# Moving the copies of transposed probabilities, a reciprocal and a convolution tap from VectorE to ScalarE

## The edit

The first bank of each transposed pair (`aTA`, `xTA`) and the bank `fT` are no longer copied by VectorE. ScalarE copies both banks of a pair with one instruction, and `fT` alone; the pairs join `PAIRED` and are freed together. For this the three transposed blocks of a head of the causal attention share a bank, and `attn0_o` reads `pT` in that layout. In `mlstm_o` the reciprocal and the addition of 1e-6 on VectorE become a logarithm (with the 1e-6 as its bias) and an exponential of the negated value on ScalarE, with VectorE waiting for them between two of its own operations. The last tap of Mamba's convolution, with the bias, is computed by ScalarE from PSUM ahead of the copy of `xi`. `ORDER` is a new interleaving of the same stages (its first lines are shown).

```diff
--- before.py
+++ after.py
@@ -93,25 +93,25 @@
          + ["xattn_out", "xattn_ln", "moe_gate", "moe_rank", "moe_pick", "moe_qkv", "moe_s0", "moe_s1", "moe_t0",
             "moe_s2", "moe_t1", "moe_s3", "moe_o0", "moe_t2", "moe_t3", "moe_o1", "moe_out", "moe_y", "moe_ln"])
 
-PAIRED = ("aSA", "mKA", "xSA", "fSA")
-WITH = {"mKB": "mKA"}
+PAIRED = ("aSA", "aTA", "mKA", "xSA", "xTA", "fSA")
+WITH = {"aTB": "aTA", "mKB": "mKA", "xTB": "xTA"}
 
 ORDER = """
-    mamba_x xattn_x attn0_x mamba_xi mamba_z attn0_q mamba_conv xattn_q xattn_c mamba_bc mamba_dt mamba_sp attn0_k
-    xattn_kv attn0_s0 attn0_s1 xattn_s0 xattn_s1 attn0_t0 xattn_s2 xattn_t0 attn0_s2 attn0_s3 attn0_t1 xattn_s3
-    xattn_t1 attn0_t2 xattn_t2 xattn_t3 mamba_m0 attn0_t3 mamba_m1 mamba_u0 mamba_u1 attn0_v mlstm_c attn0_s4
-    attn0_s5 mamba_c0 mamba_c1 mamba_m2 mamba_m3 mamba_u2 xattn_o0 mamba_s0 mamba_s1 attn0_o0 attn0_t4 attn0_t5
...
+    mamba_x attn0_x mamba_xi xattn_x mamba_z xattn_c mamba_conv attn0_q mamba_bc xattn_q mamba_dt mamba_sp attn0_k
+    xattn_kv attn0_s0 xattn_s0 xattn_s1 xattn_s2 xattn_t0 attn0_s1 attn0_s2 attn0_t0 attn0_s3 mamba_m0 mamba_m1
+    attn0_t1 mamba_u0 attn0_t2 mamba_u1 attn0_t3 xattn_t1 attn0_v attn0_s4 xattn_s3 attn0_s5 mamba_c0 mamba_c1
+    mamba_m2 mamba_s0 mamba_s1 mamba_m3 mamba_u2 mamba_u3 attn0_t4 xattn_t2 attn0_o0 xattn_t3 xattn_s4 xattn_s5
...
 """.split()
 assert sorted(ORDER) == sorted(FIRST + SECOND + THIRD)
 
@@ -451,18 +451,13 @@
                         elif s.startswith("attn0_t"):
                             p = int(s[7:])
                             ring.taken(pe, f"aSB{p}")
-                            A = ring.open(pe, f"aTA{p}")
                             src = pr[:, p % 2, :]
-                            for h in range(2):
-                                pe.transpose(A[:, h * T:h * T + P], src[:, h * P:(h + 1) * P], ident[:, :])
-                                last = pe.transpose(A[:, h * T + P:(h + 1) * T], src[:, T + h * T:T + h * T + P],
-                                                    ident[:, :])
-                            last.then_inc(ring.full(f"aTA{p}"), 1)
-                            Bk = ring.open(pe, f"aTB{p}")
-                            for h in range(2):
-                                last = pe.transpose(Bk[:, h * P:(h + 1) * P],
-                                                    src[:, T + h * T + P:T + (h + 1) * T], ident[:, :])
-                            last.then_inc(ring.full(f"aTB{p}"), 1)
+                            for h, n in enumerate(("aTA", "aTB")):
+                                bk = ring.open(pe, f"{n}{p}")
+                                pe.transpose(bk[:, 0:P], src[:, h * P:(h + 1) * P], ident[:, :])
+                                pe.transpose(bk[:, P:T], src[:, T + h * T:T + h * T + P], ident[:, :])
+                                pe.transpose(bk[:, T:T + P], src[:, T + h * T + P:T + (h + 1) * T], ident[:, :])\
+                                    .then_inc(ring.full(f"{n}{p}"), 1)
                         elif s.startswith("attn0_o") and s != "attn0_out":
                             j = int(s[7:])
                             if j == 0:
@@ -474,8 +469,8 @@
                                 for k in range(2):
                                     for i in range(4):
                                         sl, h = (2 * j + i // 2) % 4, i % 2
-                                        rhs = pT[:, sl, h * T:(h + 1) * T] if k == 0 else \
-                                            pT[:, sl, 512 + h * P:512 + (h + 1) * P]
+                                        rhs = pT[:, sl, 384 * h:384 * h + T] if k == 0 else \
+                                            pT[:, sl, 384 * h + T:384 * (h + 1)]
                                         c = 256 * ones + (P if k else 0)
                                         lh = onesv[:, :] if ones else v0[:, k, 128 * j + 32 * i:128 * j + 32 * i + 32]
                                         last = mm(bk[32 * i:32 * i + 32, c:256 * ones + T], lh, rhs,
@@ -877,7 +872,9 @@
                             p = int(s[7:])
                             if p >= 4:
                                 ring.made(act, f"aO{(p - 4) // 2}")
-                            copy_out(f"aTB{p}", pT[:, p % 4, 512:768])
+                            pair = ring.both(act, f"aTA{p}", f"aTB{p}")
+                            A(pT[:, p % 4, :].rearrange("p (h n) -> p h n", h=2), pair[:, :, 0:384], ACT.Copy)\
+                                .then_inc(ring.free(f"aTA{p}"), 1)
                         elif s.startswith("attn0_o") and s != "attn0_out":
                             j = int(s[7:])
                             if j >= 2:
@@ -911,6 +908,12 @@
                                   bias=acol[:, 0, 2 * q + h:2 * q + h + 1])
                                 A(d[:, 384 * h + T:384 * (h + 1)], bk[:, T:T + P], ACT.Exp,
                                   bias=acol[:, 1, 2 * q + h:2 * q + h + 1]).then_inc(ring.free(f"{n}{q}"), 1)
+                        elif s.startswith("mlstm_o"):
+                            j = int(s[7:])
+                            r = rinv[:, j, :]
+                            act.wait_ge(sig("norm_ready"), j + 1)
+                            link(A(r, r, ACT.Ln, bias=epsc[:, 1:2]))
+                            A(r, r, ACT.Exp, scale=-1.0).then_inc(sig("norm_inverse"), 1)
                         elif s == "mlstm_mean":
                             ring.taken(act, "mean")
                             A(hsq, hcT, ACT.Square).then_inc(sig("hsq_ready"), 1)
@@ -958,6 +961,10 @@
                             copy_out("x3T", mT)
                         elif s == "mamba_xi":
                             for i in range(2):
+                                bk = ring.made(act, f"xi{i}")
+                                for ct in (2 * i, 2 * i + 1):
+                                    A(cvF[:, ct, :], bk[:, ct % 2 * T:(ct % 2 + 1) * T], ACT.Identity,
+                                      scale=W["convw"][:, ct, KC - 1:KC], bias=W["convb"][:, ct:ct + 1])
                                 copy_out(f"xi{i}", xp[:, 2 * i:2 * i + 2, KC - 1:])
                         elif s == "mamba_z":
                             for i in range(2):
@@ -1022,9 +1029,9 @@
                             g, qt = u // 2, u % 2
                             if u >= 4:
                                 ring.made(act, "xO0")
-                            bk = ring.made(act, f"xTB{u}")
-                            A(xpT[:, g % 2, 1, :, qt * P:(qt + 1) * P], bk[:, :].rearrange("p (m q) -> p m q", m=4),
-                              ACT.Copy).then_inc(ring.free(f"xTB{u}"), 1)
+                            pair = ring.both(act, f"xTA{u}", f"xTB{u}")
+                            A(xpT[:, g % 2, :, :, qt * P:(qt + 1) * P], pair.rearrange("p k (m q) -> p k m q", m=4),
+                              ACT.Copy).then_inc(ring.free(f"xTA{u}"), 1)
                         elif s.startswith("xattn_o") and s != "xattn_out":
                             j = int(s[7:])
                             inverse(f"xO{j}", T, xri[j])
@@ -1057,6 +1064,11 @@
                                     last = A(xpr[:, g % 2, (m0 + m) * P:(m0 + m + 1) * P], bk[:, m * P:(m + 1) * P],
                                              ACT.Exp, bias=xnm[:, g % 2, m0 + m:m0 + m + 1])
                                 last.then_inc(ring.free(f"{n}{g}"), 1)
+                        elif s.startswith("moe_t"):
+                            g = int(s[5:])
+                            bk = ring.made(act, f"fT{g}")
+                            A(fpT[:, g, :, :], bk[:, :].rearrange("p (m q) -> p m q", m=4), ACT.Copy)\
+                                .then_inc(ring.free(f"fT{g}"), 1)
                         elif s.startswith("moe_o") and s != "moe_out":
                             j = int(s[5:])
                             inverse(f"fO{j}", CAP, fri[j])
@@ -1142,12 +1154,6 @@
                             dve.tensor_reduce(m[:, 0:2], pair[:, :, 0:T], AX.X, ALU.max, negate=True)
                             dve.tensor_reduce(m[:, 2:4], pair[:, :, T:T + P], AX.X, ALU.max, negate=True)\
                                 .then_inc(sig("attn0_max"), 1)
-                        elif s.startswith("attn0_t"):
-                            p = int(s[7:])
-                            if p >= 4:
-                                ring.made(dve, f"aO{(p - 4) // 2}")
-                            bk = ring.made(dve, f"aTA{p}")
-                            dve.tensor_copy(pT[:, p % 4, 0:512], bk[:, :]).then_inc(ring.free(f"aTA{p}"), 1)
                         elif s.startswith("attn0_o") and s != "attn0_out":
                             j = int(s[7:])
                             weighted(f"aO{j}", T, rinv[:, j % 2, :], oT[:, j, :])
@@ -1193,9 +1199,8 @@
                             ring.taken(dve, "ebc")
                             r = rinv[:, j, :]
```

(39 more changed lines are left out.)

## The program it belongs to

```python
def _L0_attn_ref(x, wq, wk, wv, wo):                  # 16 heads of 32, causal, softmax over 256 keys
    scores = jnp.einsum('bhqd,bhkd->bhqk', q, k) * SCALE
    attn = jax.nn.softmax(scores, axis=-1)             # causal mask before it
    out = jnp.einsum('bhqk,bhkd->bhqd', attn, v)
    return out.transpose(0, 2, 1, 3).reshape(b, s, QKV) @ wo.T
...
def _mlstm_parallel_stabilized(q, k, v, igate_preact, fgate_preact):   # 8 heads of 32
    C = qk * D
    normalizer = jnp.maximum(jnp.abs(jnp.sum(C, axis=-1, keepdims=True)), jnp.exp(-max_log_D))
    C_norm = C / (normalizer + EPS)                    # EPS = 1e-06
    return jnp.einsum('bhst,bhtd->bhsd', C_norm, v)
...
def _mamba_forward(...):
    xt = jnp.pad(jnp.transpose(xi, (0, 2, 1)), ((0, 0), (0, 0), (D_CONV - 1, 0)))
    xc = lax.conv_general_dilated(xt, conv_w[:, None, :], window_strides=(1,), padding='VALID', feature_group_count=D_INNER, dimension_numbers=('NCH', 'OIH', 'NCH'))
    xc = _silu(xc + conv_b[None, :, None])             # D_CONV = 4 taps, D_INNER = 512
    ...
    h = dA * h + dBx                                   # a scan over 256 steps, 16 states a channel
    y_t = jnp.sum(h * C_t[:, None, :], axis=-1)
...
x = _layernorm(x + _L0_attn_ref(x, ...), axis=-1)      # causal attention
x = _layernorm(x + _L0_xattn_ref(x, ctx_1024, ctx_1024, ...), axis=-1)   # mLSTM
x = _layernorm(x + _L0_ffn_ref(x, ...), axis=-1)       # 16 columns, one chosen for each token
x = _layernorm(x + _L1_attn_ref(x, ...), axis=-1)      # Mamba
x = _layernorm(x + _L1_xattn_ref(ctx_1024, ctx_1024, x, mask_1x1xSxS2_ik0, ...), axis=-1)   # 16 heads of 16
x = _layernorm(x + _L1_ffn_ref(x, ...), axis=-1)       # half of the tokens chosen, attention among them
return x
```

## Baseline

| | before |
|---|---|
| median of three executions | 7050.86 us (7035.72 to 7061.73) |
| profiled execution, its time | 7055.1 us |
| its span | 7053.4 us |
| granted TensorE clock, mean | 0.834 |
| TensorE (PE) busy | 5565.6 us, 79% of the span |
| VectorE (DVE) busy | 5248.9 us, 74% |
| ScalarE (ACT) busy | 3563.8 us, 51% |
| GpSimd (POOL) busy | 273.2 us, 4% |

### Its profile

The page is one execution under the profiler, slowest core; times in us unless marked ns, Lnnn a source line. Parts: engine busy times, 40 slices in busy tenths (PEclk is TensorE's granted clock), DMA queues, the critical chain, the costliest instruction groups (busy, mean ns, idle before and its releaser), DMA issues.

```text
span 7053.4 us, 106774 instructions
## 1 busy us (share of the span) xinstructions
PE 5565.6 (79%) x40130; PEld 3835.2 (54%) x40130; DVE 5248.9 (74%) x8234; ACT 3563.8 (51%) x8903; POOL 273.2 (4%) x239
## 2 busy tenths in 40 slices
PE   5688787888778887778887788887788887788865
PEld 3455555555555555555555555555555555555543
DVE  2677778777778777788777787777887777877776
ACT  2455554555455555545555455555555555454543
POOL 0000000000000000000000000000000000000000
PEclk7688888888888888888888888888888888888877
DMA  1111111111101111111111111111111111111110
GB/s 59 51 52 40 48 42 43 50 47 43 48 33 50 53 42 48 41 41 50 53 37 49 38 44 53 47 43 46 38 46 53 43 49 41 39 50 53 37 49 15
DMA packets 132078, 318.29 MB, mean 45 GB/s; under 512 B 12577, under 2 KB 80313, under 8 KB 123217
## 3 DMA queue, kind: packets, MB, share of 16 engines
q1 hardware_dynamic: 131536, 310.76, 13.4%
HBM read 267.69 MB, written 42.99 MB: 44 GB/s over the span
## 4 chain that ended last, share of the span: by engine, by line
DMA 29%; DVE 26%; PE 25%; issue 8%; ACT 7%; SPq 3%; POOL 2%; DVEq 0%; ACTq 0%
DMA x<-in_x 18%; DMA second<-dx_rows 6%; PE bank L406 5%; DMA dx_rows<-second 4%; DVE second L1322 3%; DVE second L1310 3%; PE bank L674 3%; DVE second L1317 3%; SPq L1639 2%; DVE first L1198 2%; PE bank L446 2%; POOL first L1500 1%; PE ybank L640 1%; PE bank L481 1%; PE bank L397 1%
## 5 line engine op out<-in xcount | busy, mean ns | idle before, releaser
L1317 DVE TENSOR_TENSOR_SCAN second<-second 128x1024 f32<-128x1024 f32 x512 | 1177.5, 2321 | 2.9 <-ACT second L988 2.8
L988 ACT ACTIVATE second<-second,anew 128x255 f32<-128x255 f32 x2048 | 856.3, 501 | 60.4 <-DMA second<-dt_rows 51.4
L1310 DVE TENSOR_TENSOR second<-second 128x1024 f32<-128x1024 f32 x512 | 617.9, 1218 | 331.5 <-DMA second<-dx_rows 242.0
L1322 DVE TENSOR_TENSOR second<-second 128x1024 f32<-128x1024 f32 x512 | 628.2, 1252 | 0.0
L1017 ACT ACTIVATE third<-bank,xnm 128x256 f32<-128x256 f32 x1024 | 397.5, 478 | 289.2 <-DVE xnm L1366 288.0
L640 PE MATMUL ybank<-second,sumi 128*32 128x256 f32 x4096 | 372.4, 458 | 169.7 <-DVE second L1322 169.3
L873 ACT ACTIVATE first<-bank,nmx 128x256 f32<-128x256 f32 x512 | 245.9, 480 | 500.0 <-DVE nmx L1143 497.4
L1366 DVE TENSOR_REDUCE xnm<-bank 128x4 f32<-128x1024 f32 x256 | 309.9, 1221 | 106.9 <-PE bank L674 106.3
L397 PE MATMUL bank<-ident,x 128*128 128x128 f32 x640 | 130.2, 365 | 314.9 <-issue 218.4
L674 PE MATMUL bank<-third 32*128 32x256 f32 x2048 | 343.1, 459 | 0.0
L1286 DVE TENSOR_SCALAR second<-second,convw,convb 128x256 f32<-128x256 f32 x128 | 44.2, 409 | 370.5 <-ACT second L834 370.5
(11 more groups left out here) (292 smaller groups left out, 12542.1 us busy)
## 6 DMA issues: line engine op xcount, KB each, us to landing
second<-dt_rows SPq DMA_DIRECT2D x128, 512.0 KB
second<-dx_rows SPq DMA_DIRECT2D x128, 512.0 KB
first<-in_wproj SPq DMA_DIRECT2D x32, 1024.0 KB, 4.9
first<-in_wcols SPq DMA_DIRECT2D x32, 1024.0 KB, 4.8
second<-bc_rows SPq DMA_DIRECT2D x256, 128.0 KB, 3.0
dt_rows<-second SPq DMA_DIRECT2D x128, 128.0 KB
dx_rows<-second SPq DMA_DIRECT2D x128, 128.0 KB
x<-in_x SPq DMA_DIRECT2D x33, 256.0 KB, 2.8
```

The costliest lines, as they stand in the source:

```text
L988: last = A(dA[u % 2][:, g, 1:T], dtR[ct % 2][:, g, 1:T], ACT.Exp, scale=anew[:, 4 * ct + g, ng:ng + 1])
L1310: TTn(hs[u % 2], dxR[ct % 2], brep[:, ng, :].unsqueeze(1).to_broadcast([P, 4, T]), ALU.mult).then_inc(sig("dBx_ready"), 1)
L1317: dve.tensor_tensor_scan(flat, dA[u % 2].rearrange("p g t -> p (g t)"), flat, 0.0, ALU.mult, ALU.add).then_inc(sig("scanned"), 1)
L1322: TTn(hs[u % 2], hs[u % 2], crep[:, u % NP, :].unsqueeze(1).to_broadcast([P, 4, T]), ALU.mult).then_inc(sig("hc_ready"), 1)
```

## Measured

Run time went down by 4.0%.

The changed kernel takes 6769.47 us (median of four executions, 6768.17 to 6772.2), the kernel before 7051.32 us (median of four, 7035.72 to 7061.73). The ratio is 0.9603, 95% interval 0.9584 to 0.9621: 282 us or 4.0% faster.

The account below looks back on a forecast made before the run. VectorE, 90% busy in the last 155 us of a 215.0 us round, was taken as the bound. Gains of 10 and 2 us make a round 203 us; thirty rounds give 360, other stages 15: 7055 - 375 = 6680 us, range 6500 to 6880.

Parts of the forecast that it names:

- The second part runs at VectorE's pace, so work removed there is time: Last 155 us of a round: VectorE, busy 139.7 us or 90%, sets the pace; 19.3 us a round leave it.
- Of 17.7 us in the second part, 2 come back and I keep 10 of 15.7: Second part: 17.7 us removed from VectorE, about 2 lost waiting for logarithm and exponential, 10 of the remaining 15.7 counted.
- The discount of 5.7 us: Second part: the part of 15.7 us not counted, for TensorE nearing its limit and copies queuing behind exponentials on ScalarE.
- ScalarE stays off the critical path in bulk, but no longer everywhere: ScalarE per round: 12.7 us added, from 111 to 124 us, about 60% of a round, mostly off the critical path.
- The taps are a near exchange and the new order gives 2 us in the first part: First 60 us: taps move from VectorE to ScalarE at little gain; projecting xi before the second transposition saves 2 us.
- The shorter stages around the loop give 15 us: Outside the thirty loop rounds: the shorter stages save 15 us in all.
- The way to the slower side: 20 transposition stages and two reciprocals each hold banks or VectorE 1 us longer: 22 us back, about 7140 us; slower: 0.04.

## Afterwards

### Why the time fell by 4%, and why the forecast was high

**What was measured.** The kernel went from 7051 to 6769 us (ratio 0.9603); forecast were 6680 us, within 6500 to 6880. The sign and the range held; the gain was 282 us where 371 were forecast.

**The main cause: neither the moved work nor the order gains anything alone; together they gain 4%.** With the new instructions in the old order the kernel took 7049 us, with the old instructions in the new order 7222 us, with both 6769 us. The time lies in the second part of a round, behind the arrival of the replicated `dx` rows for which VectorE waits once a round. Means over five rounds, in us:

| order | instructions | VectorE busy | VectorE idle | length | VectorE waits for TensorE | for ScalarE | TensorE waits for VectorE | TensorE clock | kernel |
|---|---|---|---|---|---|---|---|---|---|
| old | old | 139.8 | 15.3 | 155.1 | 12.2 | 0.9 | 27.8 | 0.81 | 7051 |
| old | new | 128.1 | 27.3 | 155.4 | 14.9 | 10.5 | 23.7 | 0.82 | 7049 |
| new | old | 144.4 | 16.7 | 161.1 | 10.5 | 3.9 | 36.2 | 0.82 | 7222 |
| new | new | 130.3 | 16.1 | 146.4 | 6.2 | 7.9 | 21.2 | 0.87 | 6769 |

In the old order 11.7 us less work on VectorE became 12.0 us more waiting, 9.6 of it for ScalarE. In one round 7.2 us of these waits were for exponentials and for the inverse deviations of two layer norms, with ScalarE's enlarged copies just ahead of them, and 2.0 us for the new logarithms and exponentials of mLSTM. In the new order the same instructions keep VectorE idle for 16 us only. Most of that is waits for TensorE, 14.9 us down to 6.2; those for ScalarE fell less, from 10.5 to 7.9. With the old instructions the new order costs 6 us a round. VectorE has 4.6 us more work in the second part then, and TensorE waits 8.4 us longer for VectorE; the work by itself is no explanation, as 4.0 us of reductions added to this part of the kernel before made it only 0.7 us longer. 30 rounds of 8.7 us in the second part and 1.0 us in the first are 291 us, the measured 282 to 287 us within the spread of the rounds.

**"The second part runs at VectorE's pace, so work removed there is time": failed.** It is the step that carried the sum, drawn from 90% busy. Seven VectorE reductions of 0.66 us a round added there cost the kernel before 0.14% and the changed kernel at most 0.2%, where 1.8% would follow if it were the pace; the idle time fell instead, from 15.3 to 12.0 us and from 16.1 to 13.1. Small changes on TensorE did not set the length either: nine stages with their mask products doubled, about 135 us in line, took 6779 us, and without them 6761 us. VectorE is idle for 16 us of the part and TensorE for 29, and a few microseconds of work went into that. That a chain from engine to engine binds the part is argued from these waits and not shown, and nothing was added to ScalarE. The Trainium skill (Perfetto Trace Analysis, Identifying the Most-Contended Engine) says that the engine with the highest occupancy is the most contended one, and to optimize it first. Here that was VectorE in this stretch, with 90%, and moving 11.7 us of its work to ScalarE in the old order gained nothing (7049 us): in this kernel the measurement decides.

**"Of 17.7 us in the second part, 2 come back and I keep 10 of 15.7": 8.7 us came, but by luck rather than by this sum.** Seven of the twenty copies stood ahead of the wait for the rows (7.4 us in one round), where a copy is free: seven reductions of 0.675 us put there cost nothing (6757 us). A copy with a duration of 0.68 us starts 0.60 us after its neighbour, so the other thirteen held VectorE for 7.8 us and not 8.8. The two reciprocals were credited with 2.1 us net (4.1 less 2). In place 2.58 us became 1.44, or 2.3 us for two, yet with the reciprocals alone put back the kernel took 6783 us, 13 to 24 us more, which is 0.4 to 0.8 us a round. The discount of 5.7 us stood for losses on TensorE and ScalarE. The waits for ScalarE did grow by 7.0 us, but those for TensorE fell by 6.0, which the forecast did not have. In the old order the same credit brought nothing at all. Credits that were too high and a gain that was not foreseen nearly offset each other.

**"ScalarE stays off the critical path in bulk, but no longer everywhere": its load was right, its weight was not priced.** Its busy time rose by 11.1 us per sequence (forecast 12.7), to 58% of the span. The size of a grown copy was near (1.03 us for 1024 columns from PSUM, 0.41 more than for 512; forecast 0.44), a tap took 0.56 us where 0.39 was estimated. A share that low did not keep VectorE from waiting for it: 10.5 us a round in the old order and 7.9 in the new, 0.9 before.

**"The taps are a near exchange and the new order gives 2 us in the first part": 1.0 us was measured,** 59.4 to 58.4 us. With the tap alone put back on VectorE the first part took 59.8 us, but the second gave 1.6 us back and the kernel took 6769 us, so the tap's move is worth nothing. The first part took 59.0 us with the new order alone and 58.9 with the new instructions alone, so the 1.0 us belongs to neither by itself.

**"The shorter stages around the loop give 15 us": none.** 29 rounds of the loop went from 214.1 to 204.6 us each, and 30 of these differences are 286 us of the 287 between the profiled spans.

**The way to the slower side** (every transposition stage and both reciprocals hold a bank or VectorE 1 us longer) is near the old order in its size: there the waits ate the 11.7 us whole. The two waits for the logarithm and the exponential were 1.0 us each, as it has them. The rest was VectorE waiting for ScalarE's results; that each stage held its banks longer was not shown.

**What stays open.** Why the new order shortens the waits for TensorE only with the new instructions, and how much of the 8.7 us is TensorE's clock. The clock was 0.81 in the second part before, 0.82 with either half of the change alone, and 0.87 with both, and TensorE's busy time over the run fell by 257 us for the same matmuls, nearly as much as the kernel gained. One and the same kernel (the one with the reciprocals back) shows rounds of 149.2 us at 0.84 and 145.7 us at 0.86, so the two go together there. But with the mask products left out the second part ran at a clock of 0.83 to 0.86 and did not get longer. No run held the clock fixed, so cause and effect are not separated. VectorE's work was moved to ScalarE and never just left out, so what the relief of VectorE is worth without the load on ScalarE is not known. Which stages of the new order matter is open too; none was moved alone.

### What to carry to other kernels

Where several engines are each busy for 60 to 90% in one fixed order, price moved work by the pair, instructions and order together: measure the new instructions in the old order as well, or a gain of the pair is taken for a gain of the move. Then compare the waits by their releaser in both orders; here the relieved engine waited for the newly loaded one in both, and the gain came with shorter waits for a third. Before summing durations, strike out the work that stands ahead of a wait for a transfer, and price the rest by the distance between two starts. A busy share of 90% doesn't make an engine the pace; adding a few microseconds to it in the stretch tests that with one run, for the places where they are put.

### What the runs showed of the hardware

The granted TensorE clock went with small changes of TensorE's load. With nine stages' mask products doubled the mean was 0.876, with them left out 0.852, and 0.869 in between, at 6779, 6761 and 6769 us. The mean lies between the two levels of 1.2 and 2.4 GHz because stretches at each alternate: of two stretches of 4 us in the changed kernel, 4 us apart, one shows 0.50 and the other 1.00. The Trainium skill (TensorE: Matmul & The Clock Gate, Part 1) says that the gate goes by how busy TensorE has been recently; these three runs agree.

Neighbouring VectorE copies of 128x512 from PSUM overlap by 0.08 us (duration 0.68, start to start 0.60).
